# Five vector sums in place of seven: adding the products of a graph attention kernel in PSUM

## The diff under test

The sums are regrouped by what TensorE itself can add. A product k = 5, 3, 4 or 2 no longer opens a bank of its own (start=False on its first matmul) but adds to what stands in the bank: product 5 to the bank of product 6, then product 3 to the same bank; product 4 to the bank of product 7; product 2 to the bank of product 1. DVE reads the bank between two such products: P1+P6 (u2), then u4 = (P6+P5) + P1, C22 = P7 + u4, C12 = (P6+P5+P3) + P1 and C21 = (P7+P4) + u2. C11 = P1+P2 is complete in PSUM, and ACT and DVE split it from there. That is five DVE adds per chunk in place of seven. A product that adds to a bank waits for the DVE or ACT read of that bank. The fourteen products of a unit are put in another order, in which the two chunks are mixed. One split of a low part per unit goes from POOL to DVE.

```diff
@@ -21,12 +21,13 @@
 
 
 
-PRODUCTS = (1, 6, 7, 5, 4, 3, 2)
+ORDER = ((0, 1), (0, 6), (0, 7), (0, 5), (1, 1), (0, 3), (0, 4),
+         (1, 6), (1, 7), (1, 5), (0, 2), (1, 3), (1, 4), (1, 2))
 
 S_AT = {5: 0, 6: 1, 7: 2, 3: 3}
 T_AT = {6: 0, 7: 1, 5: 2, 4: 3}
 
-BLOCKS = (22, 21, 12, 11)
+BLOCKS = ((0, 22), (0, 12), (0, 21), (1, 22), (0, 11), (1, 12), (1, 21), (1, 11))
 
 
 def graph_attention_layernorm(
...
@@ -137,10 +138,11 @@
 
         def bank(j, k, n):
 
-            banks = (vs_psum[:, 0, 0:n], vs_psum[:, 0, N:N + n], q_psum[:, 0, 0:n],
-                     q_psum[:, 1, 0:n], vs_psum[:, 1, 0:n], vs_psum[:, 1, N:N + n])
-            at_bank = 7 * j + PRODUCTS.index(k)
-            return banks[at_bank % 6 if at_bank < 12 else at_bank - 10]
+            if k in (1, 2):
+                return (vs_psum[:, 0, 0:n], q_psum[:, 1, 0:n])[j]
+            if k in (6, 5, 3):
+                return (vs_psum[:, 0, N:N + n], vs_psum[:, 1, 0:n])[j]
+            return (q_psum[:, 0, 0:n], vs_psum[:, 1, N:N + n])[j]
 
         wqk_loaded = [sem(f"wqk_loaded{c}") for c in range(CH)]
         w_loaded = sem("w_loaded")
...
@@ -255,12 +255,16 @@
             return ap.rearrange("p (e n) -> p e n", n=HALF)
 
 
-        PLACE = {11: 0, 12: 1, 21: 2, 22: 3}
+        PLACE = {12: 0, 21: 1, 22: 2}
 
         def c_of(u, j, which):
 
             chunk, h = {11: (j, 0), 12: (j, 1), 21: (2 + j, 0), 22: (2 + j, 1)}[which]
-            return as_q(tmp[:, j, PLACE[which], 0:columns(u)]), chunk, h
+            c = bank(j, 2, columns(u)) if which == 11 else tmp[:, j, PLACE[which], 0:columns(u)]
+            return as_q(c), chunk, h
+
+        def c_hi_count(u, j, which):
+            return 8 * (u - 1) + BLOCKS.index((j, which)) + 1
 
         block = ctx.enter_context(nc.Block())
 
...
@@ -385,50 +389,35 @@
 
             def product(u, j, k):
 
-                if k == 1:
-                    if j == 0:
-                        reached(pe, v_lo_done, elements(u)[0] - 1)
-                        for g in UNITS[u]:
-                            wait_x_lo(pe, g, 0)
-                    else:
-                        pe.wait_ge(u2_done, nth(u, 0))
-                if k == 6:
-                    if j == 0:
-                        pe.wait_ge(s_lo_done, 4)
-                        for g in UNITS[u]:
-                            wait_t_lo(pe, g, 0)
-                    else:
-                        pe.wait_ge(u3_done, nth(u, 0))
-                if k == 7 and j == 1:
-                    pe.wait_ge(c22_done, nth(u, 0))
+                if k == 1 and j == 0:
+                    reached(pe, v_lo_done, elements(u)[0] - 1)
+                    for g in UNITS[u]:
+                        wait_x_lo(pe, g, 0)
+                if k == 6 and j == 0:
+                    pe.wait_ge(s_lo_done, 4)
+                    for g in UNITS[u]:
+                        wait_t_lo(pe, g, 0)
+                if k == 6 and j == 1:
+                    pe.wait_ge(v_lo_done, elements(u)[0])
                 if k == 5:
-                    if j == 0:
-                        for g in UNITS[u]:
-                            wait_t_lo(pe, g, 1)
-                    else:
-                        pe.wait_ge(c21_done, nth(u, 0))
+                    for g in UNITS[u]:
+                        wait_t_lo(pe, g, 1)
+                    pe.wait_ge(u2_done, nth(u, j))
+                if k == 3:
+                    for g in UNITS[u]:
+                        wait_x_lo(pe, g, 1)
+                    pe.wait_ge(u4_done, nth(u, j))
                 if k == 4:
-                    if j == 0:
-                        pe.wait_ge(v_lo_done, elements(u)[0])
-                    else:
-                        pe.wait_ge(c12_done, nth(u, 0))
-                if k == 3:
-                    if j == 0:
-                        for g in UNITS[u]:
-                            wait_x_lo(pe, g, 1)
-                    else:
-                        pe.wait_ge(u2_done, nth(u, 1))
+                    pe.wait_ge(c22_done, nth(u, j))
                 if k == 2:
-                    if j == 0:
-                        pe.wait_ge(p1_copied, nth(u, 0))
-                    else:
-                        pe.wait_ge(u3_done, nth(u, 1))
+                    pe.wait_ge(p1_copied, nth(u, j))
+                opens = k in (1, 6, 7)
                 to = bank(j, k, columns(u))
                 n = 0
                 for jj in range(2):
                     for tiles, x, t in (((m_hi, s_hi), x_hi, t_hi), ((m_hi, s_hi), x_lo, t_lo), ((m_lo, s_lo), x_hi, t_hi)):
                         mm = nc.tensor.matmul(to, weight(tiles, k, jj, j), operand(x, t, u, k, jj),
-                                              start=(n == 0), stop=(n == 5))
+                                              start=(opens and n == 0), stop=(n == 5), skip_group_check=not opens)
                         n += 1
                 mm.then_inc(product_done, 1)
 
...
@@ -446,11 +435,12 @@
                 first = u > 0 and E == elements(u)[0]
                 for i in (0, 2, 3, 1) if first else range(CH):
                     if first and i == 0:
-                        pe.wait_ge(c_lo_done, 6 * (u - 1) + 4)
+                        pe.wait_ge(c_lo_done, 5 * (u - 1) + 3)
                     if first and i == 3:
-                        pe.wait_ge(c_lo_done, 6 * u)
+                        pe.wait_ge(c_lo_done, 5 * u)
+                        pe.wait_ge(c_lo_late, 3 * (u - 1) + 2)
                     if first and i == 1:
-                        pe.wait_ge(c_lo_late, 2 * u)
+                        pe.wait_ge(c_lo_late, 3 * u)
                     for data, mov in ((x_hi, moving_hi), (x_hi, moving_lo), (x_lo, moving_hi)):
                         mm = nc.tensor.matmul(vs_psum[:, E % 2, V0 + LEFT:S0 + P], data[:, slot, i, E % PACK, :],
                                               mov[:, i, 3:q + 1:q - 3, :], start=(n == 0), stop=(n == 3 * CH - 1))
...
@@ -477,12 +467,11 @@
                     pe.wait_ge(q0_lo_done, CH)
                     right(0)
                 else:
-                    for j in range(2):
-                        for k in PRODUCTS:
-                            product(u, j, k)
-                            if j == 0 and k == 6:
-                                attend(here[0] - 1)
-                    pe.wait_ge(c11_done, nth(u, 0))
+                    for n, (j, k) in enumerate(ORDER):
+                        product(u, j, k)
+                        if n == 1:
+                            attend(here[0] - 1)
+                    pe.wait_ge(c_lo_late, 3 * (u - 1) + 1)
                     left(here[0])
                     right(here[0])
                 for e, E in enumerate(here[1:], 1):
...
@@ -515,10 +504,13 @@
                 if u == 1 and j == 0:
                     act.wait_ge(s_lo_done, 4)
                 act.wait_ge(product_done, products(u, j, 1))
-                nc.scalar.activation(tmp[:, j, PLACE[11], 0:n], bank(j, 1, n), ACT.Copy).then_inc(p1_copied, 1)
+                nc.scalar.activation(tmp[:, j, PLACE[12], 0:n], bank(j, 1, n), ACT.Copy).then_inc(p1_copied, 1)
 
             def split_c(u, j, which):
-                act.wait_ge({22: c22_done, 21: c21_done, 12: c12_done, 11: c11_done}[which], nth(u, j))
+                if which == 11:
+                    act.wait_ge(product_done, products(u, j, 2))
+                else:
+                    act.wait_ge({22: c22_done, 21: c21_done, 12: c12_done}[which], nth(u, j))
                 c, chunk, h = c_of(u, j, which)
                 nc.scalar.activation(q_out(moving_hi, u, chunk, h), c, ACT.Copy).then_inc(c_hi_done, 1)
 
...
@@ -597,19 +589,19 @@
                     if more:
                         split_x(2 * u + 1, 0)
                     normalise(before[-2])
+                    copy_p1(u, 1)
                     split_c(u, 0, 22)
                     if more:
                         split_x(2 * u + 1, 1)
+                    split_c(u, 0, 12)
                     split_c(u, 0, 21)
                     normalise(before[-1])
-                    split_c(u, 0, 12)
-                    copy_p1(u, 1)
-                    split_c(u, 0, 11)
-                    split_c(u, 1, 22)
                     if more:
                         split_t(2 * u + 1, 0)
+                    split_c(u, 1, 22)
+                    split_c(u, 0, 11)
+                    split_c(u, 1, 12)
                     split_c(u, 1, 21)
-                    split_c(u, 1, 12)
                     split_c(u, 1, 11)
                     if more:
                         split_t(2 * u + 1, 1)
...
@@ -671,7 +663,7 @@
                                         f32(t_part(t_hi, u, g, 2 * part)), ALU.subtract).then_inc(t_lo_done, 1)
 
             def split_c(u, j, which):
-                pool.wait_ge(c_hi_done, 8 * (u - 1) + 4 * j + BLOCKS.index(which) + 1)
+                pool.wait_ge(c_hi_done, c_hi_count(u, j, which))
                 c, chunk, h = c_of(u, j, which)
```

(67 more changed lines are left out.)

## What the kernel has to compute

```python
# x: (128, 128, 512) float32, adj: (128, 128, 128) of 0 and 1, three weights 512 x 512
output = x @ weight
q, k = x @ wq, x @ wk
alpha = maximum(einsum('bno,bmo->bnm', q, k), 0) * (adj != 0)
alpha = softmax(alpha, axis=1)
y = x + einsum('bnm,bmo->bno', alpha, output)
return (y - mean(y)) / sqrt(var(y) + 1e-5)      # over the last axis
```

## Baseline

| what | value |
|---|---|
| time, median of 3 runs | 888.25 us (886.18 to 888.44) |
| time of the profiled execution | 888.66 us |
| its span in the trace | 886.8 us |
| granted TensorE clock, mean | 0.998 |
| PE busy | 871.1 us (98%) |
| DVE busy | 720.0 us (81%) |
| POOL busy | 655.9 us (74%) |
| ACT busy | 495.3 us (56%) |
| DVE adds of products (L766) | 224 in all, of them 210 of 128x512 |

### Its profile

One profiled execution on the slowest core, in us unless ns is written; L12 is line 12 of the kernel. 1 busy time (PEld: TensorE's weight loads), 2 busy tenths in 40 slices (PEclk: granted clock), 3 DMA queues, 4 the chain that ended last, 5 costly groups with the idle time before them and its releaser, 6 DMA issues.

```text
span 886.8 us, 13884 instructions
## 1 busy us (share of the span) xinstructions
PE 871.1 (98%) x4898; PEld 784.9 (89%) x4898; DVE 720.0 (81%) x1590; ACT 495.3 (56%) x948; POOL 655.9 (74%) x481
## 2 busy tenths in 40 slices
PE   9999999999999999999999999999999999999996
PEld 5879989898898989989898898989989898898996
DVE  3887878889787888878878787887878878788775
ACT  5554655646565564654646556464664646556454
POOL 3998696877868778697877868778687786968530
PEclk9999999999999999999999999999999999999999
DMA  8151533525243351533616334252533616334141
GB/s 307 36 190 49 181 98 107 186 65 196 97 133 129 105 193 60 167 98 105 201 51 204 103 114 149 95 189 73 166 96 107 202 49 191 119 101 162 40 140 48
DMA packets 46869, 113.10 MB, mean 128 GB/s; under 512 B 5200, under 2 KB 5200, under 8 KB 42576
## 3 DMA queue, kind: packets, MB, share of 16 engines
q1 hardware_dynamic: 46800, 112.22, 38.7%
HBM read 78.64 MB, written 33.55 MB: 127 GB/s over the span
## 4 chain that ended last, share of the span: by engine, by line
PE 89%; DVE 5%; POOL 3%; ACT 1%; issue 1%; DMA 0%; ACTq 0%; DVEq 0%; POOLq 0%
PE vs_psum L439 26%; PE vs_psum L430 19%; PE vs_psum L455 18%; PE q_psum L430 14%; PE out_psum L465 10%; DVE probs_lo L828 2%; POOL t_sum L665 1%; DVE v_lo L833 1%; ACT v_hi L529 1%; POOL t_lo L670 1%; DVE alpha L810 1%; POOL s_lo L681 1%; POOL x_lo L641 1%; DVE neg_max L817 0%; PE out_psum L352 0%
## 5 line engine op out<-in xcount | busy, mean ns | idle before, releaser
L641 POOL TENSOR_TENSOR x_lo<-xT_raw,x_hi 128x1024 fp32r<-128x1024 f32 x62 | 149.4, 2421 | 83.8 <-ACT x_hi L502 65.1
L546 ACT ACTIVATE x_rows<-x_rows,shift,rstd 128x512 f32<-128x512 f32 x128 | 102.7, 815 | 167.6 <-DVE shift L858 163.4
L670 POOL TENSOR_TENSOR t_lo<-t_sum,t_hi 128x1024 fp32r<-128x1024 f32 x62 | 150.2, 2433 | 47.7 <-ACT t_hi L510 47.7
L439 PE MATMUL vs_psum<-moving_hi,x_hi 128*128 128x384 f32 x512 | 171.9, 336 | 0.0
L439 PE MATMUL vs_psum<-moving_hi,x_lo 128*128 128x384 f32 x512 | 171.6, 335 | 0.0
L439 PE MATMUL vs_psum<-moving_lo,x_hi 128*128 128x384 f32 x512 | 171.6, 335 | 0.0
L455 PE MATMUL vs_psum<-moving_hi,x_hi 128*128 128x256 f32 x512 | 143.9, 281 | 1.5 <-DVE moving_lo L876 1.5
L455 PE MATMUL vs_psum<-moving_hi,x_lo 128*128 128x256 f32 x512 | 144.5, 282 | 0.0
L455 PE MATMUL vs_psum<-moving_lo,x_hi 128*128 128x256 f32 x512 | 144.3, 282 | 0.0
L687 POOL TENSOR_TENSOR rstd<-var_eps,minus_half 128x1 f32<-128x1 f32 x128 | 73.7, 576 | 79.2 <-DVE var_eps L853 79.2
L676 POOL TENSOR_TENSOR moving_lo<-tmp,moving_hi 128x512 fp32r<-128x512 f32 (+1 forms) x96 | 119.4, 1267 | 11.4 <-ACT moving_hi L523 11.4
(11 more groups left out here) (117 smaller groups left out, 2057.6 us busy)
## 6 DMA issues: line engine op xcount, KB each, us to landing
xT_raw<-xT SPq DMA_DIRECT2D x32, 1024.0 KB, 5.7
x_rows<-rows SPq DMA_DIRECT2D x128, 256.0 KB, 3.9
y_rows<-x_rows SPq DMA_DIRECT2D x128, 256.0 KB, 2.9
adj<-adjT SPq DMA_DIRECT2D x32, 256.0 KB, 4.4
wqk_raw<-wqkT SPq DMA_DIRECT2D x4, 512.0 KB, 5.2
w_raw<-w SPq DMA_DIRECT2D x1, 1024.0 KB, 10.2
```

Source lines behind the costliest of these rows:

```text
L439: mm = nc.tensor.matmul(vs_psum[:, E % 2, V0:V0 + LEFT], data[:, slot, i, E % PACK, :], mov[:, i, 0:3, :], start=(n == 0), stop=(n == 3 * ...
L546: nc.scalar.activation(x_rows[:, E % RING, :], x_rows[:, E % RING, :], ACT.Identity, bias=shift[:, c:c + 1], scale=rstd[:, c:c + 1]).then_ ...
L641: nc.gpsimd.tensor_tensor(x_lo[:, g % 3, 2 * part:2 * part + 2, :, :], xT_raw[:, 2 * part:2 * part + 2, :, :], f32(x_hi[:, g % 3, 2 * part ...
L670: nc.gpsimd.tensor_tensor(t_part(t_lo, u, g, 2 * part), t_sum[:, 2 * part:2 * part + 2, :, :], f32(t_part(t_hi, u, g, 2 * part)), ALU.subt ...
```

## Timing with the edit

The kernel now needs 1.5% more time.

The changed kernel takes 901.63 us (median of 5 runs, 899.88 to 902.62) against 887.70 us before (5 runs): a ratio of 1.0154, 95% interval 1.0141 to 1.0167. That is 13.9 us, or 0.93 us for each of the 15 full units.

A forecast was written before the change was run, and what follows sets the result against it. The prediction took TensorE to bound the kernel. Waits of 1.15 us at product 5, 0.3 at product 3 and 0.3 at the second chunk's u2 were taken as 1.4 us per unit: 888.3 + 15 x 1.4 = 909 us, range 896 to 919.

The forecast's parts named there:

- Two smaller terms: Waits before product 3 (u4) and the second chunk's u2: about 0.3 us each per unit, beside product 5's 1.15 us.
- TensorE bounds the kernel: Whole kernel: TensorE is busy for 871.1 of 886.8 us, and the change removes no matmul.
- the four adds per unit that DVE is spared: On DVE: about four adds of 0.67 us per unit go, less one split taken from POOL; by itself this brings nothing.
- Product 5 starts about 1.15 us late: First chunk, nearly each of 15 full units: product 5 waits for u2, queued behind two find_shift; some 1.15 us later.
- Some 2.3 us of DVE work before u4: Residual, statistics, mean and eps, and statistics precede u4, for which product 3 waits: 0.3 us more per unit.
- As much again on average: Second chunk's u2: POOL holding up find_shift or the mask ahead of it costs another 0.3 us on average per unit.
- The strongest way to the other side: DVE reaches u2 earlier, TensorE's 15.7 us outside busy time shrink by a third: 883 us; faster by over 0.3% had 0.06.

## Looking back

### Why the prediction was right, and where its sizes were off

The prediction said that the kernel would be slower, 909 us in a range of 896 to 919, because TensorE would wait for DVE in each unit. It measured 901.6 us against 887.7 us before. Direction and main mechanism were right. Two smaller terms were put too high, and a gain was put at nothing.

The main cause of the outcome: product 5 of the first chunk, which now adds to the bank of product 6, must wait until DVE has read that bank for u2, and u2 stands in DVE's queue behind two find_shift (one-column instructions of the layer normalisation) that POOL makes late. TensorE sat idle for 15.8 us before such products, 16 times. Two runs show it from both sides. With that one wait put into the kernel before, u2 moved to just behind the two find_shift as in the change, and nothing else of the regrouping, the time rose from 888.4 to 905.7 us. With three sums (u2, u4 and C22 of the first chunk) moved forward in DVE's queue of the changed kernel, and TensorE's work untouched, it fell from 901.6 to 883.4 us.

Point by point:

- TensorE bounds the kernel, and the four adds per unit that DVE is spared bring nothing by themselves. Right as to the bound: DVE's busy time fell by 27 us, TensorE's stayed at 871 us, and the time rose. Not right as to "nothing": with the waits ordered away the regrouped kernel ran in 883.4 us, 5.0 us below the kernel before. The gain is taken up below.
- Product 5 starts about 1.15 us late in nearly each full unit, because u2 stands behind a first find_shift that lasts until POOL's subtraction ends and a second that waits for POOL's rstd. Right in place, cause and size: 1.18 us in the unit followed here, 1.16 on average over the 15 full units. With u2 ahead of both find_shift the wait was gone (892.8 us). The Trainium skill, "SBUF — State Buffer", section "Who interferes with whom", says that a DVE instruction with two SBUF inputs contends with a GpSimd instruction that reads SBUF, calls the port pair that the two share an exclusive lock, and says that issue order decides who blocks. The trace of this subtraction agrees: find_shift reads both its inputs from SBUF, and in the changed kernel it began 0.42 us into POOL's subtraction, lasted 1.99 us and ended with it (433.57 and 433.55). With u2 put ahead of it, it began 1.43 us into the subtraction, lasted 0.99 us and ended with it again (428.25 and 428.23), while u2, with one input in PSUM, ran its usual 0.69 us in the middle of that subtraction.
- Some 2.3 us of DVE work before u4 cost about 0.3 us more, at product 3. Too large: product 3 started without a wait that the trace lists (437.83, a normal 0.22 us after the matmul before it), because product 5 had already been pushed back by 1.18 us. Only its second matmul came 0.06 us later than usual. The term is real but hidden behind the first one: as soon as product 5 was freed, product 3 was 0.61 us late.
- As much again on average where POOL holds up find_shift or the mask ahead of the second chunk's u2. It cost nothing: POOL did hold up a find_shift there (1.16 us), but DVE was still early and itself waited 0.43 us for TensorE's product 6. With u4 and C22 moved ahead of mean and eps as well, so that POOL's rstd came late, it did happen, 1.0 us a unit (897.5 us).
- The sum was loosely made: 1.15, 0.3 and 0.3 are 1.75, and 1.4 was taken without a reason. That it was too high by half, 1.4 us a unit against 0.93 measured (13.9 us over 15 units), comes from the two terms of 0.3 and from the gain that was left out.
- What was not in the sum is a gain of 0.45 us a unit. In the kernel before, the attention product of a unit's first element waited for probs_lo, the low part of the softmax weights, which DVE makes. It began at 451.26 where 450.91 was possible, 0.35 us late, and its second matmul followed after 0.33 us in place of 0.23. In the changed kernel neither is lost. The unit then adds up: 1.18 and 0.08 us at product 5 (late start, then the first pitch after it) and 0.06 at product 3, less 0.35 and 0.10, is 0.87 us. The traced spans differ by 13.0 us, 0.87 us for each of the 15 full units.

TensorE at that place in the kernel before:

```profile
450.74 0.34 PE L439 MATMUL vs_psum<-moving_hi,x_lo 128*128 128x384 f32 x1
451.26 0.50 PE L465 MATMUL out_psum<-v_hi,probs_hi 128*128 128x512 f32 x1 [0.19 <-DVE probs_lo L828]
451.59 0.39 PE L465 MATMUL out_psum<-v_lo,probs_hi 128*128 128x512 f32 x1
```

Where that gain comes from is read from traces, not shown by a run made for it. probs_lo is a DVE instruction on SBUF data beside POOL's x_lo subtractions. In the kernel before, in the traced unit, POOL and then DVE:

```profile
446.30 4.76 POOL L641 TENSOR_TENSOR x_lo<-xT_raw,x_hi 128x1024 fp32r<-128x1024 f32 x2 [1.23 <-DVE moving_lo L803]
```

```profile
449.92 1.28 DVE L828 SCALAR_TENSOR_TENSOR probs_lo<-exps,inv_sum,probs_hi 128x128 fp32r<-128x128 f32 x1
```

And in the changed kernel with the three sums moved forward (883.4 us):

```profile
443.30 4.76 POOL L633 TENSOR_TENSOR x_lo<-xT_raw,x_hi 128x1024 fp32r<-128x1024 f32 x2 [1.23 <-DVE moving_lo L785]
```

```profile
447.46 0.76 DVE L810 SCALAR_TENSOR_TENSOR probs_lo<-exps,inv_sum,probs_hi 128x128 fp32r<-128x128 f32 x1
```

In both, probs_lo ends some 0.15 us after POOL does (451.20 after 451.06, 448.22 after 448.06). What changed is when POOL begins. It starts once the last low part is split, 2.45 us after TensorE's first value matmul before (446.30 less 443.85) and 1.91 us after it now (443.30 less 441.39). It is not that TensorE is pushed back by its wait for u2. In the kernel before with only that wait added (905.7 us) TensorE is pushed back as much, but POOL still begins 2.36 us after the first value matmul in each of the 15 full units, and the attention product is still some 0.26 us late. In all kernels with five sums POOL begins 1.9 us after, whatever they wait for. One difference is that C11 no longer needs a DVE add between its last product and its split. So the regrouping did bring something, through POOL and probs_lo, which the prediction's sum had left out. At 883.4 us it is 0.45 us a unit less some 0.11 still lost at product 3 (begun 0.04 us late, the next matmul 0.07 later than usual): 15 x 0.34 is 5.1 us, and the time stands 5.0 us below the kernel before. Which part of the regrouping moves POOL's start, the spared add or the new order of the splits on ACT, POOL and DVE, no run separates.

The strongest way to the other side was put as 883 us, by TensorE's time outside its busy time shrinking by a third, because lighter DVE and POOL would not hold back the find_shift. The find_shift was held as before (1.99 us after 2.01). 883 us was reached all the same, but through probs_lo, and only once the queue was put in order.

### What to carry to other kernels

Fewer instructions on an engine that does not bound the kernel are worth nothing until a wait of the bounding engine ends earlier; and a fusion that makes the bounding engine reuse what another engine reads turns that engine's queue order into its own critical path. Before such a change, take from the trace when each result that will be waited for can be ready, with everything that stands ahead of it in its engine's queue and what those instructions wait for, and put that result ahead of instructions that are held anyway. Do it one wait at a time and look at the trace again: two sums moved too far forward, ahead of the mean and eps from which POOL makes rstd, made rstd late, and through it a later sum, for which TensorE waited 1.0 us.

### What the runs showed of the hardware

- A matmul that starts after a wait costs more than the wait: it is shown with 0.47 us in place of 0.39, and the one behind it starts after 0.31 us in place of 0.23 (changed kernel, 435.01 and 435.32). This 0.08 us is lost in each of the 15 full units. The matmul begins 0.15 us after the DVE sum that it waited for ends.
- In the changed kernel TensorE adds to a PSUM bank in which an earlier group has ended and which DVE has read meanwhile; a matmul that does not start after a wait is no longer for it (0.39 us and a pitch of 0.23 in either kernel). The Trainium skill, "PSUM — Partial Sum Buffer", section "The four PSUM rules", says: "Hardware allows a synchronised read of a partial sum in the middle of an accumulation group." The traces agree as far as the time goes: in the changed kernel with three sums moved forward (883.4 us), with those reads in each unit, the view of waits lists no wait of TensorE for a DVE sum.
- A find_shift, a DVE instruction on one column, takes 0.15 us alone. Of 126 listed one by one, 43 in the kernel before and 73 in the changed one took from 0.29 to 2.16 us, and every one of these ended within 0.03 us of the end of a wide POOL instruction (`t_lo`, `x_lo` or `t_sum`) that ran beside it. Its place relative to POOL's, not its size, sets its time. Of the DVE sums listed one by one, which have one input in PSUM, none took more than 0.69 us, POOL busy or not. Not every POOL instruction holds a find_shift: in the kernel before, one that began at 433.64 took its 0.15 us although POOL's one-column rstd is shown from 433.56 to 434.11, and so in nearly every unit.
